# Other rows' layer norm and key/value products beside the main stream, with three x buffers for the own rows

## What was changed

The own rows come first, with three x buffers (the third lies where `xcv` is later); beside them two main items run, whose products go half by half (`main_half`), the first half of the columns as soon as the first four tiles are there. Then 24 other tiles follow, and behind each of the eight transpose groups of a tile stands a piece of the main stream: one pair after groups 0 to 6, seven after group 7, so 14 a tile. `kv` of other rows takes 2 tiles (256 columns) in place of 3 (384), from one `xcv` buffer in place of two; since 256 rows are no whole number of blocks of 96, an eviction takes several pieces (`other_runs`). The normalised tile has one buffer in place of two. `ln` of the next tile no longer stands ahead of `nm` of this one. The weights of the main stream are loaded from the start on, once the first x tiles are there, in place of after the last `vt`. Twelve feed-forward items (`FIRST`) stand ahead of query head 0. Before attention 416 main pairs are done, where it was 32. The transposes stay on TensorE.

```diff
@@ -28,6 +28,8 @@
 LAG = 4
 RING = 4
 TAIL = 5
+FIRST = 12
+LNM = 14
 
 
 def _alibi_slopes(n=NH):
@@ -109,10 +111,10 @@
 
 M["xtile"] = 101760
 M["xntok"] = 134528
-M["vT"] = 150912
-M["wkv"] = 159104
-M["xcv"] = 175488
-assert M["xcv"] + 49152 <= 229344
+M["vT"] = 142720
+M["wkv"] = 150912
+M["xcv"] = 167296
+assert M["xcv"] + 16384 <= M["at"]
 
 M["atT"] = 101760
 M["wo"] = 167296
@@ -140,11 +142,13 @@
 def main_items():
 
     ffn = [(kind, ic) for ic in range(IC) for kind in ("g", "u")]
-    items, done = [("q", 0)], 0
-    total = len(ffn) + NH - 1 - TAIL
+    items, done = ffn[:FIRST] + [("q", 0)], FIRST
+    start = 32 * (FIRST + 1)
+    total = 32 * (len(ffn) + NH - TAIL) - start
     for h in range(1, NH):
 
-        upto = int(total * (2 * h - 1) / (NU + 1) - h) // 2 * 2
+        at = start + total * (2 * h - 1) // (NU + 1)
+        upto = (at // 32 - 1 - h) // 2 * 2
         items += ffn[done:upto] + [("q", h)]
         done = upto
     return items + ffn[done:]
@@ -154,22 +158,41 @@
 NPAIR = 32 * len(ITEMS)
 
 
+def other_runs(x):
+
+    runs, o = [], 256 * x
+    while o < 256 * (x + 1):
+        blk, r = o // OTH, o % OTH
+        n = min(OTH - r, 256 * (x + 1) - o)
+        whole = (256 * (x + 1) - o) // OTH
+        if r == 0 and whole > 1:
+            runs.append((o - 256 * x, whole * OTH, blk, 0, whole))
+            o += whole * OTH
+        else:
+            runs.append((o - 256 * x, n, blk, r, 1))
+            o += n
+    return runs
+
+
+def x_buf(i):
+
+    return i % 3 if i < 8 else i % 2
+
+
+def x_turn(i):
+
+    return sum(x_buf(j) == x_buf(i) for j in range(i + 1))
+
+
+def x_after(i):
+
+    return next((j for j in range(i + 1, 32) if x_buf(j) == x_buf(i)), None)
+
+
 def schedule():
 
-    ev = [("ln", 0)]
-    for i in range(32):
-        if i + 1 < 32:
-            ev.append(("ln", i + 1))
-        ev.append(("nm", i))
-        for g in range(8):
-            ev.append(("tr", i, g))
-        if i in (3, 7):
-            ev.append(("kv", i // 4))
-        if i >= 8 and (i - 8) % 3 == 2:
-            ev.append(("kv", 2 + (i - 8) // 3))
-    for q in range(8):
-        ev.append(("vt", q))
-    pos, released = 0, 0
+    ev = []
+    pos, released = 64, 0
 
     def main(upto):
         nonlocal pos
@@ -183,13 +206,39 @@
             ev.append(("rel", released))
             released += 1
 
-    main(32)
+
+    for i in range(8):
+        ev.append(("ln", i))
+        ev.append(("nm", i))
+        if i >= 4:
+            ev.append(("mh", (i - 4) // 2, 0, 16 * (i % 2), 16 * (i % 2) + 16))
+        for g in range(8):
+            ev.append(("tr", i, g))
+        if i in (3, 7):
+            ev.append(("kv", i // 4))
+    ev.append(("mh", 0, 1, 0, 32))
+    ev.append(("mh", 1, 1, 0, 32))
+
+    for i in range(8, 32):
+        ev.append(("ln", i))
+        ev.append(("nm", i))
+        release()
+        for g in range(8):
+            ev.append(("tr", i, g))
+            main(pos + (1 if g < 7 else LNM - 7))
+        if i % 2 == 1:
+            ev.append(("kv", 2 + (i - 8) // 2))
+    for q in range(8):
+        ev.append(("vt", q))
+        main(pos + 1)
+    main(32 * (FIRST + 1))
     release()
     bound = 12
-    total = NPAIR - 32 - 32 * TAIL
+    start = pos
+    total = NPAIR - start - 32 * TAIL
     for n in range(NU + 1):
-        base = 32 + total * n // (NU + 1)
-        share = 32 + total * (n + 1) // (NU + 1) - base - bound
+        base = start + total * n // (NU + 1)
+        share = start + total * (n + 1) // (NU + 1) - base - bound
         load = []
         for t in range(SLOTS):
             w = 300
@@ -274,11 +323,12 @@
     wring = sb("wring", [128, RING, HC, 128], BF16)
     sgs = sb("sgs", [128, 2, 512], F32)
     hst = sb("hst", [128, 2, TQ], BF16)
-    xtile = sb("xtile", [128, 2, HID], F32)
-    xntok = sb("xntok", [128, 2, HID], BF16)
+    xtile = [sb(f"xtile{i}", [128, HID], F32, at="xtile", off=i * 16384) for i in (0, 1)]
+    xtile.append(sb("xtile2", [128, HID], F32, at="xcv"))
+    xntok = sb("xntok", [128, HID], BF16)
     vT = sb("vT", [128, S], BF16)
     wkv = sb("wkv", [128, 2, HC, 128], BF16)
-    xcv = [sb(f"xcv{i}", [128, HC, 384], BF16, at="xcv", off=i * 24576) for i in (0, 1)]
+    xcv = sb("xcv", [128, HC, 256], BF16)
     atT = sb("atT", [128, NH, TQ], BF16)
     wo = sb("wo", [128, 2, HC, 128], BF16)
     sst = sb("sst", [128, 2, TQ], F32)
...
@@ -324,12 +374,11 @@
                       (mask, maskd))
             for j, (dst, src) in enumerate(consts):
                 q.dma_start(dst[:], src[:, :]).then_inc(SM[f"c{j}"], 16)
-            for i in range(32):
-                if i >= 2:
-                    q.wait_ge(SM["xn"], i - 1)
+            def x_load(i):
                 src = (x_own[i * 128:(i + 1) * 128, :] if i < 8
                        else x_oth[(i - 8) * 128:(i - 7) * 128, :])
-                q.dma_start(xtile[:, i % 2, :], src).then_inc(SM[f"x{i % 2}"], 16)
+                q.dma_start(xtile[x_buf(i)][:], src).then_inc(SM[f"x{x_buf(i)}"], 16)
+
             def at_store(m):
                 q.wait_ge(SM["at"], m + 1)
                 q.dma_start(at_d[m // 2, :, 512 * (m % 2):512 * (m % 2) + 512], at[:, m % 2, :]
@@ -349,8 +398,14 @@
                 q.wait_ge(SM["h"], ic + 1)
                 q.dma_start(h_d[ic, :, :], hst[:, ic % 2, :]).then_inc(SM[f"hd{ic % 2}"], 16)
 
+            x_load(0)
+            x_load(1)
+            x_load(2)
             for ev in sched:
-                if ev[0] == "spread" and ev[1] >= 1:
+                if ev[0] == "nm" and x_after(ev[1]) is not None:
+                    q.wait_ge(SM["xn"], ev[1] + 1)
+                    x_load(x_after(ev[1]))
+                elif ev[0] == "spread" and ev[1] >= 1:
                     at_store(ev[1] - 1)
                 elif ev[0] == "rel" and ITEMS[ev[1]][0] == "u":
                     h_store(ITEMS[ev[1]][1])
@@ -394,10 +449,9 @@
         @block.gpsimd
         def _(g):
             g.dma_start(I_bf[:], ident[:, :]).then_inc(SM["c6"], 16)
+            g.wait_ge(SM["x1"], 16)
             for f in range(2):
                 g.dma_start(wkv[:, f, :, :], wkv4[f, :, :, :]).then_inc(SM["wkv"], 16)
-            g.wait_ge(SM["vte"], 8)
-            g.wait_ge(SM["kv"], 20)
             for k, (kind, idx) in enumerate(ITEMS):
                 if k >= RING:
                     g.wait_ge(SM["fm"], k - RING + 1)
@@ -431,13 +485,13 @@
                 for c in range(4):
                     cc = 4 * g + c
                     ins = t.matmul(P[:, S_BK[k % 2], c * 128:(c + 1) * 128],
-                                   xntok[:, i % 2, cc * 128:(cc + 1) * 128], I_bf[:],
+                                   xntok[:, cc * 128:(cc + 1) * 128], I_bf[:],
                                    start=True, stop=True)
                 ins.then_inc(SM["trp"], 1)
 
             def kv(x):
                 t.wait_ge(SM["wkv"], 32)
-                t.wait_ge(SM["trev"], 32 * (x + 1) if x < 2 else 64 + 24 * (x - 1))
+                t.wait_ge(SM["trev"], 32 * (x + 1) if x < 2 else 64 + 16 * (x - 1))
                 if x >= 1:
                     t.wait_ge(SM["kve"], 2 * x)
                 for f in range(2):
@@ -446,14 +500,14 @@
                             out = P[:, (PV_BK, RS_BK)[f], :]
                             rhs = xn[:, cc, 512 * x:512 * x + 512]
                         else:
-                            out = P[:, (PV_BK, RS_BK)[f], 0:384]
-                            rhs = xcv[x % 2][:, cc, :]
+                            out = P[:, (PV_BK, RS_BK)[f], 0:256]
+                            rhs = xcv[:, cc, :]
                         ins = t.matmul(out, wkv[:, f, cc, :], rhs,
                                        start=(cc == 0), stop=(cc == HC - 1))
                     ins.then_inc(SM["kv"], 1)
 
             def vt(q):
-                t.wait_ge(SM["kve"], 20)
+                t.wait_ge(SM["kve"], 28)
                 if q >= 2:
                     t.wait_ge(SM["vte"], q - 1)
                 else:
@@ -463,6 +517,17 @@
                     ins = t.matmul(P[:, S_BK[q % 2], c * 128:(c + 1) * 128],
                                    vT[:, j * 128:(j + 1) * 128], I_bf[:], start=True, stop=True)
                 ins.then_inc(SM["vtp"], 1)
+
+            def main_half(k, half, lo, hi):
+                if lo == 0:
+                    t.wait_ge(SM[f"w{k % RING}"], 16)
+                    t.wait_ge(SM["trev"], 32 * (half + 1))
+                for cc in range(lo, hi):
+                    ins = t.matmul(P[:, 2 * k + half, :], wring[:, k, cc, :],
+                                   xn[:, cc, 512 * half:512 * half + 512],
+                                   start=(cc == 0), stop=(cc == HC - 1))
+                if half == 1 and hi == HC:
+                    ins.then_inc(SM["fm"], 1)
 
             def main(lo, hi):
                 for p in range(lo, hi):
...
@@ -614,10 +681,10 @@
             nac = [0]
 
             def ln(i):
```

(31 more changed lines are left out.)

## The computation

```python
xn = _layernorm(x)                          # over the last axis, eps 1e-5
qkv = xn @ Wqkv                             # 32 heads of q (4096), one k (128), one v (128)
scores = einsum('bqhd,bkd->bhqk', q, k) * d ** -0.5
scores = where(pos_k <= pos_q, scores + slopes * (pos_k - pos_q), -1e30)
s = einsum('bhqk,bkd->bqhd', softmax(scores), v).reshape(B, S, H) @ Wo
gate = einsum('bsh,ih->bsi', xn, Wg) * ag   # 11008 rows of Wg, Wu
up = einsum('bsh,ih->bsi', xn, Wu) * au
g = silu(einsum('bsi,hi->bsh', silu(gate) * up, Wd) * ad)
x = x + s * g
```

## Where the time went without the edit

| what | us |
|---|---|
| median of the runs | 5890.01 |
| the profiled execution's own time | 5884.82 |
| its span on the slowest core (core 5) | 5883.3 |
| TensorE (PE) busy, share of the span | 5484.6, 93% |
| VectorE (DVE) busy | 2409.9, 41% |
| ScalarE (ACT) busy | 2056.2, 35% |

### One profiled run, no edit

One profiled execution on the slowest core, in us unless ns is written; L12 is line 12 of the kernel. 1 busy time (PEld: TensorE's weight loads), 2 busy tenths in 40 slices (PEclk: granted clock), 3 DMA queues, 4 the chain that ended last, 5 costly groups with the idle time before them and its releaser, 6 DMA issues.

```text
span 5883.3 us, 81814 instructions; the slowest of 8 cores (5868.8 to 5883.3 us)
## 1 busy us (share of the span) xinstructions
PE 5484.6 (93%) x27680; PEld 2617.3 (44%) x27680; DVE 2409.9 (41%) x5047; ACT 2056.2 (35%) x3866; POOL 194.2 (3%) x371
## 2 busy tenths in 40 slices
PE   2545999999999999999999999999999999999999
PEld 1233444444444444444444444444444444444444
DVE  4443456555555556555555566555000000000000
ACT  2332455555555555454455555454000000000000
POOL 0000000000000000000000000000000000000000
PEclk9666999999999999999999999999999999999999
DMA  4333433333333333333333333333765665555554
GB/s 131 130 134 102 78 66 68 72 67 67 65 68 66 72 68 68 66 65 68 65 69 73 66 67 70 62 70 68 181 165 111 135 145 119 117 117 119 120 118 103
DMA packets 127956, 541.34 MB, mean 92 GB/s; under 512 B 13504, under 2 KB 21824, under 8 KB 92992
## 3 DMA queue, kind: packets, MB, share of 16 engines
q0 software_dynamic: 52848, 339.79, 33.3%
q1 hardware_dynamic: 74704, 196.31, 9.6%
HBM read 811.34 MB, written 64.49 MB: 149 GB/s over the span
## 4 chain that ended last, share of the span: by engine, by line
PE 82%; DMA 6%; DVE 5%; ACT 3%; issue 2%; SPq 1%; DVEq 0%; ACTq 0%; POOLq 0%
PE P L477 44%; PE P L602 20%; PE P L586 6%; PE P L520 4%; PE P L497 4%; PE P L510 4%; DMA xtile<-x_oth 3%; DVE bst L619 3%; DMA xtile<-x_own 1%; DVE xntok L632 1%; ACT u L816 1%; SPq L362 1%; DMA hC<-h_d 1%; DMA s_d<-sst 1%; PE P L528 0%
## 5 line engine op out<-in xcount | busy, mean ns | idle before, releaser
L477 PE MATMUL P<-xn,wring 128*128 128x512 bf16 x13056 | 3139.6, 380 | 12.0 <-DMA wring<-wq 11.9
L477 PEld LDWEIGHTS P<-xn,wring 128*128 128x128 bf16 x13056 | 1262.3, 98 | 1375.8 <-issue 23.1
L824 ACT ACTIVATE p<-u 128x512 bf16<-128x512 f32 (+15 forms) x1536 | 752.8, 493 | 857.9 <-DVE u L647 856.6
L666 DVE TENSOR_TENSOR acc<-acc,u 128x512 f32<-128x512 f32 (+15 forms) x1472 | 762.3, 518 | 527.1 <-ACT u L816 349.1
L816 ACT ACTIVATE u<-P,skp 128x512 f32<-128x512 f32 (+15 forms) x1536 | 818.2, 545 | 262.5 <-PE P L497 184.0
L647 DVE TENSOR_TENSOR u<-u,mb 128x512 f32<-128x512 f32 (+15 forms) x1536 | 757.0, 518 | 8.7 <-DVE acc L666 6.5
L602 PE MATMUL P<-hA,wd 128*128 128x512 bf16 x2560 | 559.2, 380 | 8.9 <-DMA wd<-wd 8.9
L497 PE MATMUL P<-qt,ktsb 128*128 128x512 bf16 (+15 forms) x1536 | 479.6, 312 | 44.6 <-ACT u L816 41.7
L744 DVE TENSOR_TENSOR sE<-gE,sE 128x512 f32<-128x512 f32 x64 | 44.3, 692 | 1113.4 <-ACT gE L882 1110.2
L510 PE MATMUL P<-p,vk 128*128 128x512 bf16 (+15 forms) x1536 | 458.8, 312 | 6.1 <-ACT p L824 5.9
L882 ACT ACTIVATE gE<-P,ad_t 128x512 f32<-128x512 f32 x64 | 44.1, 689 | 1167.8 <-PE P L602 1137.1
(11 more groups left out here) (55 smaller groups left out, 2291.5 us busy)
## 6 DMA issues: line engine op xcount, KB each, us to landing
wring<-wg POOLq DMA_DIRECT2D x86, 1024.0 KB, 8.6
wring<-wu POOLq DMA_DIRECT2D x86, 1024.0 KB, 8.4
xtile<-x_oth SPq DMA_DIRECT2D x24, 2048.0 KB, 8.0
wd<-wd POOLq DMA_DIRECT2D x64, 704.0 KB, 7.8
wd<-wd POOLq DMA_DIRECT2D x64, 672.0 KB, 7.7
wring<-wq POOLq DMA_DIRECT2D x32, 1024.0 KB, 8.2
wo<-wo POOLq DMA_DIRECT2D x32, 1024.0 KB, 10.7
h_d<-hst SPq DMA_DIRECT2D x86, 256.0 KB, 6.1
```

The lines of the kernel that those rows point to most:

```text
L477: ins = t.matmul(P[:, st + half, :], wring[:, k % RING, cc, :], xn[:, cc, 512 * half:512 * half + 512], start=(cc == 0), stop=(cc == HC - 1))
L666: ins = v.tensor_tensor(acc[:, n % 2, 512 - N:512], acc[:, n % 2, 512 - N:512], ub[half][:, o:o + N], ALU.max)
L824: s.activation(pb[half][:, 2 * o:2 * o + N], ub[half][:, o:o + N], AF.Exp).then_inc(SM["p"], 1)
```

## Timing with the edit

Faster: a run takes 3.3% less time than it did.

| what | before | after |
|---|---|---|
| time in undisturbed runs, us | 5885.32 to 5890.01 | 5692.78 to 5694.5 |
| the profiled execution's own time, us | 5884.82 | 5694.5 |
| its span on the slowest core, us | 5883.3 (core 5) | 5692.9 (core 0) |
| span of core 5, us | 5883.3 | 5687.3 |
| ratio after / before | | 0.9671, 95% interval 0.9643 to 0.9699 |

The kernel became 3.3% faster, about 194 us. (The median of all four runs, 6021.93 us, holds executions in which the cores of one die were granted a lower clock; the ratio leaves such runs of both kernels out.)

What follows compares the result with a forecast made beforehand. One x buffer's chain was taken to set the pace up to about 575 us, TensorE from 600 us. Savings of 184 + 14 + 40 = 238 us gave 5650 us, range 5600 to 5740.

Steps and rivals of the forecast that it cites:

- The main cause: Other rows, ahead of attention: TensorE is half busy there, so main pairs placed among their tiles come nearly free.
- The stage's price: Other rows: two tiles with their 28 main pairs take 31 us, so 24 tiles 370 us against 384 before.
- The estimated 5 us of waiting for two tiles: Other rows: TensorE waits some 5 us at the odd tile for evictions, the next rstd and normalising, shorter wait included.
- 184 us saved behind the start of attention: From attention on: 384 main pairs fewer at 0.48 us each save 184 us, as TensorE sets the time.
- VectorE at 45%: From attention on: VectorE only 45% busy, given as the reason why 384 pairs fewer save 184 us.
- The estimate for the own rows: Own rows, with three buffers, two main items and early weights: end some 40 us sooner, first-weights wait included.
- 14 us for the other rows: Other rows: the saving entered in the sum, beside 370 us forecast for the stage against 384 us before.
- The way in which it could have ended slower: Other rows: 9 us gaps holding TensorE's clock at half, 732 us instead of 370, about 6012 us; over 2% slower 0.03.

## Afterwards

### Why the prediction was right, and where its sum was not

Forecast were 5650 us, a range of 5600 to 5740 and 0.87 for faster by over 2%. The kernel took 5692.8 to 5694.5 us, 3.3% less. Direction and mechanism held; the expected gain of 238 us was 194. On core 5, where it was 196.0 us, one term missed by 56.5 us, another by 23.4 us the other way, and 8.9 us were left out; that the sum came this near is in part luck.

**The main cause, right.** The prediction said that the main pairs among the other rows (the tiles of which a core needs only keys and values) come nearly free, because TensorE idles there. With the pairs taken out of that stage and done behind it, nothing else changed, the kernel took 5817.35 us in place of 5694.5: attention started 121 us later, because the same 336 pairs cost 145.1 us there and 24.1 us among the other rows. They fill 69.6 us of TensorE's idle time, and the transposes and products take 51.4 us less busy time, at a mean granted clock of 0.92 in place of 0.66. That interleaving is about 121 us of the 194. The rest is what other savings ahead of attention leave after attention gave back less than the price of the pairs: the own rows are 42 us shorter, the wait for the first weights is gone (11.9 us), and the stage of the other rows, without any pairs in it, is 35.0 us shorter than before. In that stage VectorE no longer waits for its loads (178.8 us of such waits before, 0.1 after), and its order, the size of the products and the buffers changed together; no run undid one of these alone, so their shares are not measured.

**The stage's price, right.** For two other tiles 31 us were forecast; the stage of 24 tiles took 364.9 us, 30.4 us for two. The estimated 5 us of waiting for two tiles was there: 64.3 us in all, 5.4 us for two. Most of it was the order on ScalarE, where the factor that normalises the next tile (rstd) stood behind the evictions of the products: with rstd ahead of them 20.3 us of these waits were left, and the kernel took 5633.99 us.

**The step that failed: 184 us saved behind the start of attention.** The prediction took 384 pairs fewer there at 0.48 us each. Attention became 127.5 us shorter. Two errors lie in this term. First the price: 0.48 us was a group's busy time divided by its count, which the note under the profile ahead of the change took for the time that a matmul takes in the stream. But when pairs stand in short groups between other matmuls, the tail of each group, which overlaps the next instruction, is counted as busy. In one long piece 328 matmuls take 70.95 us, 0.216 us each and 0.43 us a pair, so 384 pairs are worth 166 us. The Trainium skill gives the same in "TensorE: Matmul & The Clock Gate", under "Wait — 56ns, not 53.3ns?": 215.7 ns from start to start for 512 columns at the full clock. The 0.216 us here agrees, and with it the price of a pair would have been right. Second, VectorE at 45% was taken as proof that nothing but TensorE bounds attention. With 91.6 pairs a unit in place of 97.5, TensorE has less to do while ScalarE evicts scores: its idle time there rose from 49.9 to 81.6 us. The other 7 us or so are busy time that did not fall with the pairs (by 159.2 us in place of 166); why is not shown. The kernel before, with nothing but twelve more items left behind attention, showed the same: 80.1 us idle, 3424.1 us of attention, 5928.35 us in all. A pair taken out of attention gave back 0.33 us of its 0.43.

**The estimate for the own rows was low.** 14 us for the other rows and 40 us for the own rows and the first weights make 54; attention started 77.4 us sooner (595.1 to 517.7 us), 10.9 us of it from the other rows and 66.5 us from the rest. The third x buffer is only about 11 us of them: with two buffers throughout the kernel took 5705.82 us. Some 16 us are at the very start, where the first transposes begin at 26.5 in place of 42.9 us, with two buffers as with three.

**The tail was left out.** The stages behind attention became 8.9 us longer on core 5. 6.5 us of it are longer waits of TensorE in the two projections (4.6 to 8.9 us and 17.9 to 20.1 us), for VectorE and for loads; no run looked for their cause. The same stretch took 1735.0 us before and 1743.9 after, but 1742.1 to 1748.5 us in the three variants of the changed kernel, whose code there is the same; so it varies by 6 us by itself, and how much of the 8.9 us comes from the change is open.

**The way in which it could have ended slower** was the clock: gaps that hold TensorE at its lower level. It did fall, to 0.50, behind each of the twelve longer waits for a normalised tile (3.83 to 5.34 us), and behind none of the eleven shorter ones (0.95 to 2.38 us): after a wait of 5.32 us the two matmuls of a pair took 1.06 us, and 4.6 us later 0.59 us again. The Trainium skill tells of such a pattern in "TensorE: Matmul & The Clock Gate", under "HAM oscillation — how this bites in real kernels": a kernel waits for its loads in every round, and each next round starts at the low clock. This trace agrees for the longer waits. But pairs and products between them brought the clock back each time, and the mean was 0.92.

### What to carry to other kernels

Work of a stage that TensorE bounds is cheapest where TensorE idles, but price both ends: what it costs among the gaps (0.07 us a pair here, 24.1/336) and what its removal really gives back (0.33 us of 0.43), because the stage that it leaves may have used it to cover other engines' waits. Price a matmul from a long uninterrupted piece or from start to start, not from busy time over count of short groups. And where one engine's list of work holds both a slow consumer's eviction and a small value that the next tile needs, put the small value first: here that order alone was worth 60 us.

### What the runs showed of the hardware

Filling gaps also speeds up the work already there: the products with the key and value weights took 85.8 us with main pairs around them and 109.7 us without, the same 768 matmuls, as TensorE's granted clock stayed nearer its 2.4 GHz level (a mean of 0.92 of it in place of 0.66). And a stage with TensorE 98.6% busy (3503.35 of 3553.20 us) gave back about a quarter less (127.5 us) than the work taken out of it costs in one long piece (166 us).
